# Four-layer GNN on one core: VectorE order in the dense stage, and destination scores by a fill scan in the fourth edge pass

### Which function is being tuned?

```python
h = jnp.maximum(_layernorm(x), 0.0)
x = x + _L0_gnn_ref(h, ...)                 # GAT, twice: softmax over a node's incoming edges
h = jnp.maximum(_layernorm(x), 0.0)
x = x + _L1_gnn_ref(h, ...)                 # 8 heads, exp(k[src] * q[dst]), normalised sums
h = jnp.maximum(_layernorm(x), 0.0)
# _L2_gnn_ref(h):
h_raw = h @ W.T + b
h = h_raw / jnp.maximum(norm(h_raw), 1e-12) * (sigmoid(h @ mag_w.T + mag_b) * 1.5)
scores = h[src] @ a_s + h[tgt] @ a_t
ex = jnp.exp(scores - segment_max(scores, tgt)[tgt])
agg = segment_sum(h[src] * (ex / (segment_sum(ex, tgt)[tgt] + 1e-10))[:, None], tgt)
x = x + clip_norm(expmap0(h + agg))
h = jnp.maximum(_layernorm(x), 0.0)
x = x + _L3_gnn_ref(h, ...)                 # two GCN layers, then @ Wp + bp
```

### Which lines change?

In the dense stage no operation is dropped. VectorE's unit is put in another order: the evacuation of `hr` (stage c) comes first, the small operations of the scales (`expmap_scale`) are taken one at a time between the `bn_stats` of x1, the rows of `x3o` and the output `oo` come after that, between steps of the layernorm's and rsqrt's small operations, and the two evacuations of `f1o` (stage a) stand between steps of the small operations that end in `unc`. ScalarE's and TensorE's programs stay as they are.

In the fourth edge pass the `aim` gather (one of two per tile) is gone. The third pass keeps every edge's own score in SBUF (`hl_score`). Before its first group, the fourth pass turns these scores by TensorE into [98, 2, 128], scans them backwards so that each edge takes the score of its destination's last edge (two scans of each half, with a carry over the tiles by way of one partition), and turns them back into `aim_score`.

```diff
--- before.py
+++ after.py
...
-                    def statistics(at):
+                    def squares(at):
 
                         d = at.back(4)
-                        take(layernorm_stats(nc, link, st, mean[:, :], dm[:, :], var[:, 0:2 * G]))
                         if d.alive(U):
                             hold(dve, s["sq"], d.n + 1, pv)
-                            link(V.tensor_scalar(var[:, 2 * G:3 * G], n2[:, d.slot, :], 1e-24, None, ALU.max))
+                            link.go(V.tensor_scalar(var[:, 2 * G:3 * G], n2[:, d.slot, :], 1e-24, None, ALU.max))
+
+                    def statistics(at):
+
+                        yield from layernorm_stats(nc, link, st, mean[:, :], dm[:, :], var[:, 0:2 * G])
                         hold(dve, s["h1_h"], min_int(at.n * 2, 2 * U), pv)
                         hold(dve, s["h2"], min_int(at.n - 3, U), pv)
-                        rsq = rt[:, at.slot, :]
-                        take(rsqrt(nc, link, rsq, var[:, :], ra[:, :], ROOT))
+                        yield from rsqrt(nc, link, rt[:, at.slot, :], var[:, :], ra[:, :], ROOT)
+
+                    def shifts(at):
+
                         if at.back(-1).alive(U) or at.back(2).alive(U):
-                            V.scalar_tensor_tensor(nm[:, at.slot, :], mean[:, :], -0.5, rsq[:, 0:2 * G],
+                            V.scalar_tensor_tensor(nm[:, at.slot, :], mean[:, :], -0.5, rt[:, at.slot, 0:2 * G],
                                                    ALU.mult, ALU.mult).then_inc(s["stats"], 1)
-                        if d.alive(U):
-                            hold(dve, s["ho"], d.n - 1, pv)
-                            take(magnitude(nc, link, fac[:, d.slot, :], em[:, d.slot, :], rsq[:, 2 * G:3 * G],
-                                           un[:, :], unc[:, :], n2[:, d.slot, :]))
-                            dve.sem_inc(s["unc"], 1)
+
+                    def norms(at):
+
+                        d = at.back(4)
+                        hold(dve, s["ho"], d.n - 1, pv)
+                        hold(dve, s["tanh"], d.n, pv)
+                        yield from magnitude(nc, link, fac[:, d.slot, :], em[:, d.slot, :], rt[:, at.slot, 2 * G:3 * G],
+                                             un[:, :], unc[:, :], n2[:, d.slot, :])
+
+                    def scales(e):
+
+                        hold(dve, s["tanh"], e.n + 1, pv)
+                        yield from expmap_scale(nc, link, ga[:, :], th[:, :], unc[:, :], gb[:, :], gc[:, :])
+                        n = link.go(V.tensor_tensor(ga[:, :], ga[:, :], fac[:, e.slot, :], ALU.mult))
+                        yield
+                        link.need(n)
 
                     x_stats(At(0, 0, 0, 4))
                     link.restart()
-                    statistics(At(-1, -1, 3, 4))
-
-                    def evacuate(at, stage, sem, out_rows, row, done):
-
-                        for q in range(2):
-                            half = slice(2 * q, 2 * q + 2)
-                            hold(dve, s[sem], at.n * 2 + (q + 1), pv)
-                            V.tensor_tensor(out_rows[:, half, :], mm[PAIR[stage, q]][:, :, 0:F2W], wide(row, F2W, 2),
-                                            ALU.add).then_inc(s[done], 1)
+                    take(statistics(At(-1, -1, 3, 4)))
+                    shifts(At(-1, -1, 3, 4))
+
+                    def evacuate(at, stage, sem, out_rows, row, done, q):
+
+                        half = slice(2 * q, 2 * q + 2)
+                        hold(dve, s[sem], at.n * 2 + (q + 1), pv)
+                        V.tensor_tensor(out_rows[:, half, :], mm[PAIR[stage, q]][:, :, 0:F2W], wide(row, F2W, 2),
+                                        ALU.add).then_inc(s[done], 1)
 
                     def unit(at):
                         a, z, b, c, d, e = (at.back(k) for k in range(6))
                         link.restart()
-                        if e.alive(U):
-                            hold(dve, s["tanh"], e.n + 1, pv)
-                            take(expmap_scale(nc, link, ga[:, :], th[:, :], unc[:, :], gb[:, :], gc[:, :]))
-                            link(V.tensor_tensor(ga[:, :], ga[:, :], fac[:, e.slot, :], ALU.mult))
-                            hold(dve, x3_out[e.slot], 16 * e.use, pv)
-                            for r in range(G):
-                                last = V.scalar_tensor_tensor(x3o[:, e.slot, r, :], hr[:, e.slot, r, 0:D], ga[:, r:r + 1],
-                                                              x1[:, e.slot4, r, :], ALU.mult, ALU.add)
-                            last.then_inc(s["x3"], 1)
                         if d.alive(U):
                             hold(dve, s["ho"], d.n - 1, pv)
                             hold(dve, s["x3"], d.n - 1, pv)
-                            evacuate(d, "c", "mmc_h", hr[:, d.slot, :, :], rbl, "hr_h")
+                            for q in range(2):
+                                evacuate(d, "c", "mmc_h", hr[:, d.slot, :, :], rbl, "hr_h", q)
+                        if at.back(-1).alive(U):
+                            x_stats(at.back(-1))
+                        if d.alive(U):
                             hold(dve, s["hr_h"], d.n * 2 + 2, pv)
                             V.tensor_scalar(em[:, d.slot, :], hr[:, d.slot, :, 258], -87.0, None, ALU.max)\
                                 .then_inc(s["em"], 1)
-                        if at.back(-1).alive(U):
-                            x_stats(at.back(-1))
-                        if e.alive(U):
-                            hold(dve, s["x3"], e.n + 1, pv)
-                            hold(dve, o_out[e.slot], 16 * e.use, pv)
-                            V.tensor_tensor(oo[:, e.slot, :, :], x3o[:, e.slot, :, :], wide(gcn_const, D, G),
-                                            ALU.add).then_inc(s["oo"], 1)
                         if z.alive(U):
                             hold(dve, s["exp"], z.n + 1, pv)
                             hold(dve, s["tp_h"], turns_before(at, "a"), pv)
@@ -1069,19 +1074,55 @@
                                                    ALU.add, ALU.max).then_inc(s["g"], 1)
                         if b.alive(U):
                             hold(dve, f2_out[b.slot], 16 * b.use, pv)
-                            evacuate(b, "b", "mmb_h", f2o[:, b.slot, :, :], rb2, "f2_h")
+                            for q in range(2):
+                                evacuate(b, "b", "mmb_h", f2o[:, b.slot, :, :], rb2, "f2_h", q)
                             hold(dve, s["f2_h"], b.n * 2 + 2, pv)
                             hold(dve, s["h2"], b.n - 3, pv)
                             V.tensor_tensor(x1[:, b.slot4, :, :], xin[:, b.slot4, :, :], f2o[:, b.slot, :, 0:D],
                                             ALU.add).then_inc(s["x1"], 1)
+                        steps = scales(e) if e.alive(U) else iter(())
+                        take(steps, 1)
+                        if b.alive(U):
                             hold(dve, s["x1"], b.n + 1, pv)
                             for r in range(G):
                                 V.bn_stats(st[:, G + r, :], x1[:, b.slot4, r, :])
+                                take(steps, 1)
+                        take(steps)
+                        squares(at)
                         link.restart()
-                        statistics(at)
+
+                        def sum_rows(r):
+                            last = V.scalar_tensor_tensor(x3o[:, e.slot, r, :], hr[:, e.slot, r, 0:D], ga[:, r:r + 1],
+                                                          x1[:, e.slot4, r, :], ALU.mult, ALU.add)
+                            if r == G - 1:
+                                last.then_inc(s["x3"], 1)
+
+                        def output():
+                            hold(dve, s["x3"], e.n + 1, pv)
+                            hold(dve, o_out[e.slot], 16 * e.use, pv)
+                            V.tensor_tensor(oo[:, e.slot, :, :], x3o[:, e.slot, :, :], wide(gcn_const, D, G),
+                                            ALU.add).then_inc(s["oo"], 1)
+
+                        steps = statistics(at)
+                        if e.alive(U):
+                            take(steps, 1)
+                            hold(dve, x3_out[e.slot], 16 * e.use, pv)
+                            for r in range(G):
+                                sum_rows(r)
+                                take(steps, 2)
+                            output()
+                        take(steps)
+                        shifts(at)
                         if a.alive(U):
                             hold(dve, f1_out[a.slot], 16 * a.use, pv)
-                            evacuate(a, "a", "mma_h", f1o[:, a.slot, :, 0:F2W], rb1, "f1_h")
+                        steps = norms(at) if d.alive(U) else iter(())
+                        for q in range(2):
+                            take(steps, 2)
+                            if a.alive(U):
```

(101 more changed lines are left out.)

### Where does the old version spend its time?

One profiled execution on the slowest core, in us unless ns is written; L12 is line 12 of the kernel. 1 busy time (PEld: TensorE's weight loads), 2 busy tenths in 40 slices (PEclk: granted clock), 3 DMA queues, 4 the chain that ended last, 5 costly groups with the idle time before them and its releaser, 6 DMA issues. The chain is left out here.

```text
span 7241.2 us, 96133 instructions
## 1 busy us (share of the span) xinstructions
PE 5031.1 (69%) x20944; PEld 3620.1 (50%) x20944; DVE 4931.6 (68%) x14135; ACT 2843.4 (39%) x7230; POOL 3522.8 (49%) x3081
## 2 busy tenths in 40 slices
PE   3187777777777748885677777777755554887565
PEld 1045666666666635554455544444433333665554
DVE  4177888888888856664899746666645666775554
ACT  0004666666666624443344434444432222442110
POOL 3703333333333348884888353444426663444776
PEclk8599898888988878887788889999976666998777
DMA  1003555555555544442677634343424554443343
GB/s 45 5 0 133 212 206 203 212 210 207 208 210 209 206 147 134 134 137 89 202 248 256 201 118 125 115 125 116 126 87 149 179 184 151 130 127 118 128 143 131
DMA packets 650994, 1098.38 MB, mean 152 GB/s; under 512 B 88604, under 2 KB 471312, under 8 KB 650567
## 3 DMA queue, kind: packets, MB, share of 16 engines
q1 hardware_dynamic: 525252, 838.20, 33.7%
q0 software_dynamic: 125440, 257.10, 12.5%
HBM read 525.89 MB, written 577.35 MB: 152 GB/s over the span
## 5 line engine op out<-in xcount | busy, mean ns | idle before, releaser
L853 POOL DMA_INDIRECT xd<-in_x_dram,index x196 | 201.8, 1030 | 1188.2 <-DMA XD<-xd 1156.6
L897 PE MATMUL mm<-wl,tt 128*128 128x264 f32 x1568 | 514.6, 485 | 381.6 <-DVE f1o L1036 374.1
L897 PE MATMUL mm<-w,tt 128*128 128x264 f32 x3136 | 749.0, 391 | 31.0 <-DVE hr L1036 12.7
L1343 POOL DMA_INDIRECT aim<-F,index x392 | 600.7, 1532 | 119.4 <-issue 118.8
L897 PEld LDWEIGHTS mm<-w,tt 128*128 128x128 f32 x3136 | 588.1, 194 | 135.7 <-issue 36.2
L897 PEld LDWEIGHTS mm<-wl,tt 128*128 128x128 f32 x1568 | 356.4, 238 | 487.4 <-issue 396.7
L1499 ACT ACTIVATE rows<-acc 128x260 f32<-128x260 f32 (+1 forms) x588 | 227.8, 387 | 870.1 <-PE acc L1490 644.7
L1343 POOL DMA_INDIRECT got<-F,index x392 | 492.5, 1256 | 127.5 <-issue 115.7
L1486 PE MATMUL acc<-got,sel 128*128 128x260 f32 (+1 forms) x1176 | 460.4, 481 | 108.2 <-DVE sel L1462 55.9
L862 POOL DMA_INDIRECT place<-PLACE,place_ix x392 | 441.0, 1125 | 105.8 <-issue 105.8
L1244 PE MATMUL kv<-wkv,ht 128*128 128x512 f32 x784 | 439.2, 690 | 14.4 <-ACT ht L2008 13.0
(11 more groups left out here) (301 smaller groups left out, 13596.9 us busy)
## 6 DMA issues: line engine op xcount, KB each, us to landing
F<-f1o SPq DMA_DIRECT2D x97, 544.0 KB
F<-f2o SPq DMA_DIRECT2D x97, 528.0 KB, 4.6
HL<-ho SPq DMA_DIRECT2D x97, 528.0 KB, 2.7
xin<-in_x_dram SPq DMA_DIRECT2D x97, 512.0 KB, 5.4
H<-h SPq DMA_DIRECT2D x97, 512.0 KB, 3.4
X<-x3o SPq DMA_DIRECT2D x97, 512.0 KB
out_dram<-oo SPq DMA_DIRECT2D x97, 512.0 KB
drow<-DSTF SPq DMA_DIRECT2D x84, 448.0 KB
```

The source lines that it names most:

```text
L853: nc.gpsimd.indirect_dma_start(out=xd[:, n % 2, t, :], out_offset=None, in_=x, in_offset=bass.IndirectOffsetOnAxis(ap=index[:, tile, 1:2], ...
L897: last = nc.tensor.matmul(mm[PAIR[stage, q]][:, r, 0:F2W], lhs[:, q, 2 * r + k, :], w[:, k, :], start=(k == 0), stop=(k == KB - 1))
L1343: nc.gpsimd.indirect_dma_start(out=buf[:, n % SLOTS, t, :], out_offset=None, in_=table, in_offset=bass.IndirectOffsetOnAxis(ap=index[:, n ...
```

### How fast was the old version?

| | before |
|---|---|
| time, median of 3 | 7221.67 us |
| profiled execution: time, span | 7243.32 us, 7241.2 us |
| busy PE, DVE, ACT, POOL | 5031.1, 4931.6, 2843.4, 3522.8 us |
| granted TensorE clock, mean | 0.846 |
| 680 to 2640 us (about the dense stage): PE, DVE, ACT busy | 1466.23, 1595.95, 1183.58 us of 1960 |
| 5480 to 6060 us (fourth edge pass): PE, DVE, ACT, POOL busy | 331.95, 400.14, 147.30, 367.80 us of 580 |

### Did it help?

Change in run time: +0.46%.

The changed kernel takes 7260.18 us (median of 10 runs, 7253.9 to 7272.68); the kernel before took 7229.82 us on the same chips (10 runs). The ratio is 1.0046, with a 95% interval of 1.0036 to 1.0056: slower by about 30 us.

The account below looks back on a forecast made before the run. VectorE was taken as the dense stage's apparent limit, with the order around the unc-exp-g loop deciding. 7222 + 90 (dense stage) - 15 (fourth pass) + 5 (third pass's product) = 7302 us; predicted 7300, range 7190 to 7410.

Parts of the forecast that it names:

- The dense stage, forecast +90 us: Dense stage: a unit goes from 20.4 to 21.3 us, 0.9 us longer, 98 times, +90 us.
- The mechanism forecast: Dense unit: ScalarE waits for unc, g needs its exp; work filling those 9.4 us moves to the other side of g.
- The stretch from g to unc: VectorE's dense unit: 11.0 us before; with the moved work, less weaving and the loop's return, 14.4 us.
- weaving the small operations between large ones: VectorE's dense unit: hides perhaps 0.1 us for each of some fourteen small steps, 1.4 us.
- exp then comes 6.8 us after unc: Dense unit: ScalarE's wait of 1.8 us for TensorE should go; VectorE gets a new wait of about 3 us.
- falls into the new wait: Dense unit: the loop's return is hidden in VectorE's new wait of about 3 us, 0.3 us a unit.
- The fourth edge pass, forecast -15 us: Fourth edge pass: it loses half its gathers, for which 15 us are taken off.
- its scores wait for their data in three groups only, 34.1 us in all: Fourth edge pass before the change: waits for gathered scores come only at the pass's start, 34.1 us in all.
- the third pass's product: Third edge pass: an extra product, adding 5 us.
- the fill scan: Fourth edge pass: the scan runs beside the first gather.

### Why was the prediction wrong in size, though right in sign?

The forecast was 7300 us, 78 us slower than before; measured is 30 us slower. The sum had two terms that were both far too small, with opposite signs: 96 us too little on one side, 153 on the other. That the time still came out slower, and within the range given, is luck: the two errors cancel in part.

**The dense stage, forecast +90 us, measured +186 us.** With VectorE's old dense order put back and all else left as changed, the kernel took 7066.65 us, 0.9762 of the kernel before, against 7260.18 with the new order: this half costs about 190 us. The mechanism forecast was right: ScalarE starts its work on a unit only when VectorE has written `unc`, VectorE's `g` needs the exp at the end of that work, and the change moved the f1o evacuation, the scales, the x3o rows and oo out of the gap between the two, to the other side of g. The parts, means over the units between 1400 and 1900 us:

| part of the unit | before | forecast | after |
|---|---|---|---|
| unc to end of exp | 7.8 | 6.8 | 6.4 |
| unc to g | 9.9 | 6.9 | 7.9 |
| g to next unc | 10.6 | 14.4 | 14.6 |
| sum | 20.4 | 21.3 | 22.4 |

The stretch from g to unc was forecast within 0.2 us, but partly by luck: it was taken as 11.0 us before where the mean is 10.6 (the forecast read unc to g as 9.4 us from one unit; the mean is 9.9, because of the loop's return), and the change added 4.0 us to it, not 3.4, so weaving the small operations between large ones gained less than was put down for it. The step that failed is "exp then comes 6.8 us after unc", taken as the last thing that g waits for. Two other things end later. SyncE issues the load of the next input rows behind the stores of x3o and oo, which VectorE now produces at the end of the unit, so the rows land after VectorE wants them: 87.2 us of waits in 1,000 us. With that load issued before these stores the kernel took 7195 us, 65 us less, and g waited for the exp as forecast. And once in four units the loop returns, for which the forecast put down nothing in front of g (it "falls into the new wait", 0.3 us a unit gained). VectorE's next instruction came 2.2 to 3.9 us after its last one before the change, and comes 5.9 to 6.4 us after it now (5.5 to 5.7 with the load early). With the load early, g is 8.1 to 8.3 us behind unc at these returns and 6.7 to 7.0 us elsewhere: some 0.35 us a unit, or 34 us of the stage, by an estimate from these rows. So without the late load and the return, g would stand where the forecast had it (6.9).

Of the 193 us between the old dense order and the new (7067 and 7260), 65 are the late load. The other 128 are the mechanism that was forecast, the return included: with the load early, unc to g is 2.7 us shorter than before the change (7.2 against 9.9) and g to unc 4.1 us longer (14.7 against 10.6). No run took the return apart from the rest. TensorE's granted clock was also lower in this stage (0.86 against 0.90, busy 1552 against 1498 us), but in the rows of the changed kernel g does not wait for TensorE, and the work of ScalarE in front of the exp waits at most 0.2 us for it.

VectorE's wait for TensorE's second half of hr (1.6 us) ends before the exp does, so nothing in these rows is lost by it. Moving the exp ahead by 0.85 us on top of the early load gave nothing (7194 us), because VectorE then waited for TensorE's product for f2o.

**The fourth edge pass, forecast -15 us, measured -168 us.** The step that failed is "its scores wait for their data in three groups only, 34.1 us in all", taken as all that the small gathers cost. With the small gathers issued again into a buffer that nobody reads, the kernel took 7419 us, 158 us more than the changed kernel, and the pass 612.5 us against 455.3: the gathers cost by being issued, not by being waited for. GpSimd had 14 gathers in a group, each 1.1 us and 0.3 us to the next, 19.6 us, against a group of 17.1 us with seven. With memsets of 1.32 us in place of the small gathers the pass took 541.1 us, so GpSimd's rate is about 86 us of it.

The other 71 us come with waits on TensorE, ScalarE and VectorE that no dependency explains. Before the change VectorE's subtraction of the maxima stood at 5749.81, though the last product that it needed had ended at 5744.98. Counted over the pass, that subtraction began over 1 us after its inputs in 13 of 28 groups (61.5 us in all, longest 8.5), and ScalarE's copy over 1 us after its product 28 times of 189 (61.6 us, longest 8.2). With the small gathers put back unread it was 9 times (33.9 us) and 17 times (69.9 us, longest 17.2); in the changed kernel and with the memsets, never. With three small gathers in a group it was four times, 1.1 to 1.4 us each, all in the first 65 us of the pass, where GpSimd had 35 and 20 gathers in a row; the pass took 462.3 us. TensorE also had a lower granted clock in the slow passes (0.68 before, busy 343 us; 0.68 with the gathers put back, 335; 0.71 with the memsets, 323; 0.79 in the changed kernel, 309); its share of the 71 us was not taken apart. What stops the engines in those waits was not found.

GpSimd looked harmless in the profile before because its busy share in the pass was 63% (367.80 of 580 us). The 0.3 us between gathers are not counted as busy, 4.2 us in a group of 14. It was not saturated even so: in the kernel before it waited 12 times, 92.8 us in all, mostly after 28 gathers in a row.

**The main cause of the measured outcome:** the new VectorE order puts 4.0 us of work a unit behind g, while the stretch in front of g, held by the late load, ScalarE's exp and the loop's return, gets only 2.0 us shorter, 98 times, +186 us; and the fourth pass, in which 14 gathers a group held GpSimd and stalled the other engines, needs only seven: its groups follow each other every 16.9 us in the mean instead of 23.1, -168 us. Small terms, the third pass's product and the fill scan, are within the +4 us that the remaining stretches show together; they were not measured alone. Whether weaving alone, without moving work across g, would gain was not tried.

### What carries over to other kernels?

Before moving work of the busiest engine within its loop, list every engine that starts from what it writes and every in-order queue behind it, the DMA issuing one too: what small operations gain by hiding behind a large one is worth little if a store that stands ahead of a load in the same queue comes 8 us or more later. The cost of an issuing engine is read from its period (instructions a group times start-to-start distance, against the group's length), not from its busy share nor from how long the reader waits for its data; and here issuing cost another 71 us beyond that period. Two halves of a change are best timed one by one: here 2.4% less and, over it, 2.9% more all but cancelled.

### What did the runs show of the hardware that was not expected?

- When GpSimd issued mostly 28 or more indirect DMAs of 128 rows in a row, other engines stood still for up to 8.5 us (17.2 us once, with the gathers put back) at points where all their inputs had long been there. With seven or ten in a row, or with memsets for seven of the 14 a group, they did not.
- The return of a loop cost VectorE 2.2 to 3.9 us in the old order and 5.9 to 6.4 us in the new one (5.5 to 5.7 with the load early). The Trainium skill, "Runtime: NRT & Kernel Launch", section "Instruction fetch mechanics", says that a taken branch to a target outside the buffered window makes the engine fetch its instructions by DMA before it goes on. The trace agrees: each of the 21 returns between the dense units, before and after, holds one packet of 8 KB of the instruction queue, and VectorE goes on 1.7 to 1.9 us after its end before, 2.2 to 2.3 us after it now. The packet starts 0.9 to 2.7 us after the branch before, 3.1 to 3.6 us now and 2.7 to 2.9 with the load early. In the old order the branch also came 0.9 us before the large evacuation ahead of it had ended; in the new one it comes 0.3 us after the small `unc`, with nothing to hide it. In the 6 us around the return shown (1802.90 to 1808.85) SyncE issues five stores and a load of 512 to 528 KB each and one store of 256 KB; that the fetch queues behind these is not shown by any run here.
- VectorE's `sel` (tensor_scalar, 128x128) took 345 ns in the changed kernel and 562 ns while GpSimd ran memsets (means over 5650 to 5850 us); with the small gathers in the memsets' place it took 350 ns.
